# A gated cross-attention and feed-forward block on one core: the last unit's VectorE order, and two score tiles computed earlier

## The chip, the cores and the metric

The kernel runs on one core of one Trainium2 chip. The metric is the device time of one execution in microseconds (us), as the median over several runs. TensorE is called PE in the profile's rows (PEld is its weight load), VectorE DVE, ScalarE ACT, GpSimd POOL and the sync engine, which issues most transfers, SP.

## What is computed

Two residual steps over x, of shape (2, 1024, 256), in float32. First a cross-attention to 77 context rows for each of the two batches, gated by tanh of a scalar; then a feed-forward net of three layers (512 to 1024 to 1024 to 256, its first input being h beside -h), whose weights are all +1 or -1, gated as well:

```python
q = query @ Wq.T + bq                       # query = layernorm(x)
c = (key @ Wk.T + bk).reshape(bs, timesteps, 2, dim)
scores = jnp.einsum('bqd,bkd->bqk', q, k)   # k, v = the halves of c
scores = jnp.where(key_mask[:, None, :], -jnp.inf, scores)
out = jnp.einsum('bqk,bkd->bqd', softmax(scores), v) @ Wfc.T + bfc
...
h = jnp.concatenate([x, -x], axis=-1)
h = jax.nn.relu(s0 * _conn_dense(k0, h)) * 2
h = jax.nn.relu(s1 * _conn_dense(k1, h)) * 2
h = s2 * _conn_dense(k2, h)
...
x = x + tanh(g_xattn[0]) * xattn(layernorm(x), ctx_1024, mask, ...)
x = x + tanh(g_ffn[0]) * ffn(layernorm(x), k0, k1, k2, s0, s1, s2)
```

## The kernel before

**Units and tiles.** The 2048 rows of x are cut into eight halves of 256 rows; a half is two tiles of 128 rows (`TB = 2`). Unit 0 holds one half, units 1, 2 and 3 hold two each (`T = 4` tiles), and unit 4, the last, holds one. While unit c is in its feed-forward net, the attention of the next unit n = c + 1 is computed between its matmuls. In the last unit nothing follows (`n is None`), and its loops `groups(c)` have one round of 128 columns for each matmul instead of two rounds of 256.

**Precision.** The activations of the net are kept as two float16 parts, hi and lo, and each product is the sum of a matmul on hi and one on lo. ScalarE mostly writes the hi part from PSUM or from a float32 block. The lo part (value minus hi) is a subtraction on VectorE where the value lies in PSUM (`block_lo`, L860), and on GpSimd where it lies in SBUF (L459, L465, L475).

**The middle layer.** Units 1 to 4 multiply the 1024x1024 middle layer in 2x2 blocks with seven block products instead of eight. The four blocks of the first layer's output, made in the order B11, B12, B22, B21, lie in the four PSUM banks `hid`. VectorE forms four differences from them (`subtract`, L854): T1 from B12 and r11, T3 from B22 and r12, T2 from B22 and T1, T4 from B21 and T2. r11 and r12 are B11 and B12 after relu, which ScalarE writes to SBUF (L536). Then TensorE runs the products (`block_product`, L1109) in the order P1 (B11), P2 (B21), P6 (T2), P7 (T3), P4 (T4), P5 (T1), P3 (B22). The table `bank_free` names, for each product, the semaphore that tells that the bank it writes to has been read for the last time. In the last unit a product is 4 groups of 4 matmuls on hi and 4 on lo, 32 in all.

**The score tiles.** The scores of a tile are two float32 matmuls with 77 columns (`query_score`, L982); each of these shows as two records in the trace. For unit 1 all four tiles are computed early, between the matmuls that precede unit 0's net (`early_tiles`), into one PSUM bank, and ScalarE copies them to SBUF (`early_scores`, L518). For the units after that the scores are computed in the transformed unit before, between P1 and P2 (`score_half`), into PSUM. VectorE then scales each tile and adds the key bias (`softmax_max`, L731), takes the row maximum (L734), and ScalarE makes the exponentials (L495), which TensorE transposes (L996) between P6 and P7.

**What sets the order.** Nothing is scheduled by a tool: every engine runs a list that is written out by hand, each instruction waiting for semaphores where it needs another engine. On TensorE the head of that list is: early tile 0, attention values of unit 0, early tiles 1 and 2, then for each of unit 0's two tiles a wait for its normalised rows (`xn_done`) and two transposes (L1243), with early tile 3 between the two tiles.

Of the kernel before, what the change touches and what calls it, by code (L numbers as in the profile page):

```python
# [9 lines left out]
P = 128  # L10
# [4 lines left out]
T = CHUNK // P  # L15
# [5 lines left out]
TB = 512 // D  # L21
HALVES = T // TB
UNITS = NC + 1
HALF = CHUNK // HALVES
WARM_UP = 9
NF = 4
Q = KH // 4

# [10 lines left out]
def flamingo_kernel(nc, x, xT, ctx_small, wkT, wvT, wq, wfc_bfc, k0, k1, k2, out):  # L39
# [7 lines left out]
    with ctx:  # L47
        def sb(name, shape, dt=f32):
            return ctx.enter_context(nc.sbuf_tensor(name, shape, dt))
# [62 lines left out]
        rstd = sb("rstd", [P, T])  # L112
        out_scale = sb("out_scale", [P, UNITS, T])
        correction = sb("correction", [P, 4, T])
        early_scores = sb("early_scores", [P, T, L])
        scores = sb("scores", [P, T, L])
        neg_max = sb("neg_max", [P, T])
        probs = sb("probs", [P, T, L])
# [27 lines left out]
        ps_V = [aux[i][:, 0:BL] for i in (1, 2)]  # L146
        ps_V2 = [hid[0][0:L, 0:D], aux[0][0:L, 512 - D:]]
        ps_qb, ps_idle = aux[3][:, 0:BL], aux[0]
        ps_early = aux[2][:, 0:T * L].rearrange("p (t l) -> p t l", t=T)

        ps_scores, ps_probsT, ps_rows, ps_nT = ([aux[i], aux[j]] for i, j in ((0, 3), (1, 3), (2, 3), (0, 1)))
        ps_scores = [s[:, 0:TB * L].rearrange("p (t l) -> p t l", t=TB) for s in ps_scores]
# [101 lines left out]
        def groups(c):  # L254


            return range(1 if c == UNITS - 1 else Q)
# [50 lines left out]
        def pair_count(c, q):  # L308

            return Q * (c - 1) + step_of(c) * (q + 1)  # L310
# [362 lines left out]
        def _(dve):  # L673
# [43 lines left out]
            def softmax_max(c, halves):  # L717

                dve.wait_ge(key_bias_done, 1)
                if c == 1:  # L720
                    dve.wait_ge(early_done, 1)
                for h in halves:
                    keys = slice(batch(c, h) * L, (batch(c, h) + 1) * L)
                    if c > 1:
                        dve.wait_ge(scores_mm[h], c - 1)
                    for i, t in enumerate(tiles_of(h)):
                        product = early_scores[:, t] if c == 1 else ps_scores[h][:, i]
                        if c == 0:
                            dve.wait_ge(first_scores_mm, i + 1)
                            product = ps_first_scores[i]  # L730
                        n = then(V.scalar_tensor_tensor(scores[:, t], product, rstd[:, t:t + 1], key_bias[:, keys],  # L731
                                                        ALU.mult, ALU.add))
                        dve.wait_ge(dve_step, n)
                        V.reduce_max(neg_max[:, t:t + 1], scores[:, t], AX.X,  # L734
                                     negate=True).then_inc(neg_max_done[h], 1)
# [112 lines left out]
            def transformed_unit(c, n):  # L848

                def subtract(name, block, q, from_block):  # L850


                    at = group(c, q)
                    V.scalar_tensor_tensor(diff[name][at], block_ps(c, block, q), 0.0, from_block[at],  # L854
                                           ALU.max, ALU.subtract).then_inc(diff_done[name], step_of(c))

                def block_lo(name, q):

                    hi, lo = operand[name]
                    V.scalar_tensor_tensor(lo[group(c, q)], block_ps(c, name, q), 0.0, hi[group(c, q)],  # L860
                                           ALU.max, ALU.subtract).then_inc(operand_lo[name], step_of(c))

                def add(dst, name, u, kept):

                    dve.wait_ge(product_mm, product_count(c, name, u))
                    return V.tensor_tensor(dst[group(c, u)], product_ps(c, name, u), kept[group(c, u)], ALU.add)  # L866

                if n is not None and n < NC:
                    dve.wait_ge(x_in[n], 16)
                if n is not None:  # L870
                    variance(queries, n)
                for q in groups(c):
                    dve.wait_ge(relu_done, 2 * Q * (c - 1) + Q + step_of(c) * (q + 1))
                    subtract("T1", "B12", q, r11)
                for q in groups(c):
                    dve.wait_ge(operand_hi["B22"], pair_count(c, q))
                    subtract("T3", "B22", q, r12)
                    dve.wait_ge(diff_done["T1"], pair_count(c, q))
                    subtract("T2", "B22", q, diff["T1"])
                    block_lo("B22", q)  # L880
                for q in groups(c):
                    dve.wait_ge(operand_hi["B21"], pair_count(c, q))
                    dve.wait_ge(diff_done["T2"], pair_count(c, q))
                    subtract("T4", "B21", q, diff["T2"])
                    block_lo("B21", q)
                if n is not None:
                    softmax_scale(n)
                    softmax_max(n, halves_of(n))
                for u in groups(c):
                    dve.wait_ge(diff_done["T3"], pair_count(c, u))  # L890
                    dve.wait_ge(p1_done, pair_count(c, u))
                    add(total["C11"], "P2", u, p1).then_inc(total_done["C11"], step_of(c))
                for u in groups(c):
                    add(u2, "P6", u, p1).then_inc(u2_done, step_of(c))
                if n is not None:
                    value_scale(n)
                for u in groups(c):
                    dve.wait_ge(u2_done, pair_count(c, u))
                    add(u3, "P7", u, u2).then_inc(u3_done, step_of(c))
                if n is not None:  # L900
                    residual(n)
                for u in groups(c):
                    dve.wait_ge(u3_done, pair_count(c, u))
                    add(total["C21"], "P4", u, u3).then_inc(total_done["C21"], step_of(c))
                for u in groups(c):
                    if n is not None and u in halves_of(n):
                        normalise(n, [u])
                    add(total["C22"], "P5", u, u3).then_inc(total_done["C22"], step_of(c))
                    add(u4, "P5", u, u2).then_inc(u4_done, step_of(c))
                for u in groups(c):  # L910
                    dve.wait_ge(u4_done, pair_count(c, u))
                    add(total["C12"], "P3", u, u4).then_inc(total_done["C12"], step_of(c))
                if n is not None:
                    split_lo(n)
                else:
                    at = slice(None), out_tiles(c, "C12", 0), tokens_of(c, "C12")
                    dve.wait_ge(total_done["C12"], pair_count(c, 0))
                    dve.wait_ge(out_hi["C12"], pair_count(c, 0))
                    V.scalar_tensor_tensor(h2[1][at], total["C12"][group(c, 0)], 0.0, h2[0][at],
                                           ALU.max, ALU.subtract).then_inc(out_lo["C12"], step_of(c))  # L920
                finish_rows(c)
# [56 lines left out]
        def _(pe):  # L978
# [101 lines left out]
            def transformed_unit(c, n):  # L1080
# [35 lines left out]
                A11, A12, A22 = W1[:, 0, 0:KH // 2], W1[:, 0, KH // 2:], W1[:, 1, KH // 2:]  # L1116
                if n is None:
                    bank_free = {"P1": operand_hi["B11"], "P2": diff_done["T1"], "P6": operand_lo["B22"],
                                 "P7": operand_lo["B21"], "P4": p1_done, "P5": total_done["C11"], "P3": u2_done}
                else:  # L1120
                    bank_free = {"P1": operand_lo["B22"], "P2": operand_lo["B21"], "P6": p1_done,
                                 "P7": total_done["C11"], "P4": u2_done, "P5": u3_done, "P3": total_done["C21"]}
# [4 lines left out]
                if n is not None:  # L1127
                    if n < NC:
                        pe.wait_ge(xT_in[n], 16)
                    pe.wait_ge(rows_done, T * (c - 1) + TB)  # L1130
                    for h in halves_of(n):
                        score_half(n, h)
                block_product("P2", A12, "B21")
                pe.wait_ge(S_done["S2"], KH // 2)
                block_product("P6", S["S2"], "T2")
# [48 lines left out]
            def early_tiles(tiles):  # L1184

                for t in tiles:
                    for k in range(KD):
                        last = query_score(ps_early[:, t], 1, t // TB, t % TB, k)
                return last

            def keep_busy(n):
# [44 lines left out]
            fold_values(1)  # L1236
            early_tiles([1])
            pe.wait_ge(xT_in[1], 16)
            early_tiles([2])
            for t in tiles_of(0):  # L1240
                pe.wait_ge(xn_done[0], t + 1)
                for k in range(KD):
                    last = nc.tensor.transpose(ps_first_nT[k][:, t * P:(t + 1) * P], xn[:, t, k * P:(k + 1) * P],  # L1243
                                               ident[:])
                    if t == TB - 1:
                        last.then_inc(first_nT_mm, 1)
                if t == 0:
                    early_tiles([T - 1]).then_inc(early_mm, 1)

            first_unit()  # L1250
            for c in range(1, UNITS):
# [39 lines left out]
```

## Time and profile before

| | |
|---|---|
| median of 3 runs | 195.77 us (195.77 to 196.17) |
| the profiled execution, its own time | 195.71 us |
| its span, first to last instruction | 193.9 us |
| TensorE busy | 187.5 us (97%) |
| VectorE, ScalarE, GpSimd busy | 133.1, 102.1, 110.6 us |

The profiled execution's time is 1.81 us more than its span: that part lies around the instructions that the trace shows. Busy times are sums of records; TensorE's matmuls overlap, so that it counts as busy where it only runs on.

### The profile page before, as it was taken

How to read it: one execution, taken by the hardware profiler on the slowest of the kernel's cores; microseconds unless marked ns; L12 is line 12 of the kernel's file. 1: busy time of each engine (PE TensorE's matmuls, PEld its weight loads, DVE VectorE, ACT ScalarE, POOL GpSimd, SP SyncE). 2: the span in 40 equal slices, each digit the busy share in tenths (PEclk: the TensorE clock that was granted, in tenths of full speed). 3: DMA queues.
4: the chain of work that ended last, by engine and by line, in shares of the span. 5: the costliest groups of instructions: out<-in, count | busy, mean ns of one | idle time of the engine just before them, and what ended most of it. 6: DMA issues, size and time to landing. Idle time of an engine off the chain costs nothing.

```text
span 193.9 us, 4473 instructions
## 1 busy us (share of the span) xinstructions
PE 187.5 (97%) x1757; PEld 165.9 (86%) x1757; DVE 133.1 (69%) x308; ACT 102.1 (53%) x225; POOL 110.6 (57%) x142
## 2 busy tenths in 40 slices
PE   7997999999999999999999999999999999997994
PEld 2976898888899888988899888988899889897992
DVE  1688986977996788447995589446994774346353
ACT  4564751429877046618876054719874167155250
POOL 3577689976599637504597035704696066227440
PEclk9999999999999999999999999999999999999999
DMA  6999400001000000003000000003000000030001
GB/s 193 330 410 410 187 2 3 2 0 54 3 0 3 0 0 5 0 0 112 0 3 0 0 3 0 0 0 113 0 5 0 0 3 0 0 112 3 0 3 54
DMA packets 4196, 9.77 MB, mean 50 GB/s; under 512 B 464, under 2 KB 1104, under 8 KB 4176
## 3 DMA queue, kind: packets, MB, share of 16 engines
q1 hardware_dynamic: 3600, 8.44, 11.7%
q10 hardware_dynamic: 576, 1.05, 1.6%
q8 instruction: 14, 0.23, 0.5%
q14 instruction: 6, 0.05, 0.1%
HBM read 7.39 MB, written 2.10 MB: 49 GB/s over the span
## 4 chain that ended last, share of the span: by engine, by line
PE 93%; DVE 3%; ACT 1%; issue 1%; DVEq 0%; ACTq 0%
PE hid L1109 44%; PE aux L1156 13%; PE hid L1095 11%; PE hid L1064 7%; PE aux L1003 3%; PE aux L982 3%; PE aux L1194 2%; PE aux L1076 2%; PE aux L1015 2%; PE hid L1164 1%; DVE diff_T L854 1%; PE hid L1024 1%; PE aux L1164 1%; PE aux L996 1%; ACT r L536 1%
## 5 line engine op out<-in xcount | busy, mean ns | idle before, releaser
L465 POOL TENSOR_TENSOR T_lo<-diff_T,T_hi 128x512 f16<-128x512 f32 x28 | 31.5, 1158 | 11.7 <-ACT T_hi L551 11.7
L475 POOL TENSOR_TENSOR h_lo<-diff_T,h_hi 128x512 f16<-128x512 f32 x20 | 23.3, 1170 | 11.5 <-ACT diff_T L567 11.5
L1109 PE MATMUL hid<-T_hi,S 128*128 128x256 f16 (+1 forms) x192 | 26.3, 259 | 0.0
L1109 PE MATMUL hid<-T_lo,S 128*128 128x256 f16 (+1 forms) x192 | 26.3, 259 | 0.0
L1095 PE MATMUL hid<-nT_hi,W 128*128 128x256 f16 (+1 forms) x128 | 21.9, 259 | 0.0
L1095 PE MATMUL hid<-nT_lo,W 128*128 128x256 f16 (+1 forms) x128 | 21.9, 259 | 0.0
L459 POOL TENSOR_TENSOR h_lo<-r,h_hi 128x512 f16<-128x512 f32 x7 | 8.1, 1157 | 21.7 <-ACT h_hi L572 21.6
L565 ACT ACTIVATE h_hi<-diff_T 128x512 f16<-128x512 f32 x20 | 12.6, 628 | 12.6 <-DVE diff_T L866 12.5
L536 ACT ACTIVATE r<-hid 128x512 f32<-128x512 f32 x14 | 8.3, 590 | 20.7 <-PE hid L1095 20.7
L1109 PEld LDWEIGHTS hid<-T_lo,S 128*128 128x128 f16 x192 | 17.3, 98 | 1.6
L1109 PEld LDWEIGHTS hid<-T_hi,S 128*128 128x128 f16 x192 | 17.3, 98 | 1.6
L1109 PE MATMUL hid<-h_lo,W 128*128 128x256 f16 (+1 forms) x128 | 17.5, 259 | 1.0 <-DVE h_lo L860 1.0
L1109 PE MATMUL hid<-h_hi,W 128*128 128x256 f16 (+1 forms) x128 | 17.6, 260 | 0.0
L551 ACT ACTIVATE T_hi<-diff_T 128x512 f16<-128x512 f32 x28 | 16.0, 622 | 0.6 <-DVE diff_T L854 0.6
L795 DVE SCALAR_TENSOR_TENSOR x_sb<-aux,out_scale,x_sb 128x256 f32<-128x256 f32 x16 | 7.1, 480 | 11.2 <-PE aux L1156 10.0
L1156 PE MATMUL aux<-W,h_hi 128*128 128x256 f16 x112 | 14.5, 273 | 0.0
L1156 PE MATMUL aux<-W,h_lo 128*128 128x256 f16 x112 | 14.5, 273 | 0.0
L854 DVE SCALAR_TENSOR_TENSOR diff_T<-hid,r 128x512 f32<-128x512 f32 x14 | 9.6, 688 | 5.7 <-ACT r L536 5.6
L1109 PEld LDWEIGHTS hid<-h_lo,W 128*128 128x128 f16 x128 | 11.4, 98 | 2.3 <-DVE h_lo L860 1.2
L1109 PEld LDWEIGHTS hid<-h_hi,W 128*128 128x128 f16 x128 | 11.1, 99 | 2.1 <-DVE B_lo L860 1.1
L1095 PEld LDWEIGHTS hid<-nT_hi,W 128*128 128x128 f16 x128 | 11.9, 98 | 1.1
L1095 PEld LDWEIGHTS hid<-nT_lo,W 128*128 128x128 f16 x128 | 11.8, 98 | 1.1
(173 smaller groups left out, 433.7 us busy)
## 6 DMA issues: line engine op xcount, KB each, us to landing
out<-x_sb SPq DMA_DIRECT2D x7, 256.0 KB, 2.4
k_sb<-k SPq DMA_DIRECT2D x3, 512.0 KB, 9.0
xT_sb<-xT SPq DMA_DIRECT2D x3, 512.0 KB, 13.1
x_sb<-x SPq DMA_DIRECT2D x3, 512.0 KB, 12.3
xT_sb<-xT SPq DMA_DIRECT2D x2, 256.0 KB, 7.7
wfc_bfc_sb<-wfc_bfc ACTq DMA_DIRECT2D x1, 384.0 KB, 7.4
wkT_sb<-wkT ACTq DMA_DIRECT2D x1, 256.0 KB, 3.5
wvT_sb<-wvT SPq DMA_DIRECT2D x1, 256.0 KB, 4.5
```

The lines of the kernel that those rows point to most:

```text
L459: nc.gpsimd.tensor_tensor(lo[group(c, q)], r11[group(c, q)], hi[group(c, q)], ALU.subtract).then_inc(operand_lo["B11"], step_of(c))
L465: nc.gpsimd.tensor_tensor(lo[group(c, q)], diff[name][group(c, q)], hi[group(c, q)], ALU.subtract).then_inc(operand_lo[name], step_of(c))
L475: nc.gpsimd.tensor_tensor(h2[1][at], total[name][group(c, u)], h2[0][at], ALU.subtract).then_inc(out_lo[name], step_of(c))
L536: return nc.scalar.activation(dst[group(c, q)], block_ps(c, name, q), ACT.Relu)
L551: nc.scalar.activation(operand[name][0][group(c, q)], diff[name][group(c, q)], ACT.Copy).then_inc(operand_hi[name], step_of(c))
L565: nc.scalar.activation(h2[0][:, out_tiles(c, name, u), tokens_of(c, name)], kept, ACT.Relu).then_inc(out_hi[name], step_of(c))
L795: V.scalar_tensor_tensor(x_tile(c, h, i), rows, out_scale[:, c, t:t + 1], x_tile(c, h, i), ALU.mult, ALU.add).then_inc(rows_done, 1)
L854: V.scalar_tensor_tensor(diff[name][at], block_ps(c, block, q), 0.0, from_block[at], ALU.max, ALU.subtract).then_inc(diff_done[name], step ...
L1064: last = nc.tensor.matmul(bank(KH + m)[:, 0:HALF], W1[:, m // NF, k, m % NF * P:(m % NF + 1) * P], h1[i][:, k], start=(k == 0 and i == 0), ...
L1095: last = nc.tensor.matmul(block_ps(c, name, q)[:, m], W0[:, k, column:column + P], nT[i][:, k, tokens], start=(k == 0 and i == 0), stop=(k ...
L1109: last = nc.tensor.matmul(product_ps(c, name, u)[:, m], weights[:, k, tile * P:(tile + 1) * P], operand[features][i][:, k, 0:width_of(c)], ...
L1156: last = nc.tensor.matmul(rows, h2[i][:, k, t * P:(t + 1) * P], W2[:, k], start=(k == 0 and i == 0), stop=(k == KH - 1 and i == 1))
```

## The change

There are two parts, which touch each other nowhere.

In the last unit VectorE's six instructions on the blocks come in another order. They were T1, T3, T2, lo of B22, T4, lo of B21; they are T1, T2, lo of B21, T3, lo of B22, T4. The last reader of B21's bank is now T4, and so P7, which overwrites it, waits for `diff_done["T4"]` instead of `operand_lo["B21"]`.

Of unit 2's four score tiles, the two of its first half are no longer computed in unit 1 between P1 and P2, but early: the early bank holds six tiles. Early tile 3 comes ahead of the first transposes, tile 4 between the two pairs of transposes, and tile 5 behind the second pair. ScalarE's copy grows from 308 to 462 columns, and VectorE reads unit 2's first half from SBUF instead of PSUM.

```diff
+EARLY = T + TB
...
-        early_scores = sb("early_scores", [P, T, L])
+        early_scores = sb("early_scores", [P, EARLY, L])
...
-        ps_early = aux[2][:, 0:T * L].rearrange("p (t l) -> p t l", t=T)
+        ps_early = aux[2][:, 0:EARLY * L].rearrange("p (t l) -> p t l", t=EARLY)
...
-                    if c > 1:
-                        dve.wait_ge(scores_mm[h], c - 1)
+                    if c > 1 and half(c, h) * TB > EARLY:
+                        dve.wait_ge(scores_mm[h], c - 2 + h)
                     for i, t in enumerate(tiles_of(h)):
-                        product = early_scores[:, t] if c == 1 else ps_scores[h][:, i]
+                        early = (half(c, h) - 1) * TB + i
+                        product = early_scores[:, early] if 0 <= early < EARLY else ps_scores[h][:, i]
...
-                for q in groups(c):
-                    dve.wait_ge(operand_hi["B22"], pair_count(c, q))
-                    subtract("T3", "B22", q, r12)
-                    dve.wait_ge(diff_done["T1"], pair_count(c, q))
-                    subtract("T2", "B22", q, diff["T1"])
-                    block_lo("B22", q)
-                for q in groups(c):
-                    dve.wait_ge(operand_hi["B21"], pair_count(c, q))
-                    dve.wait_ge(diff_done["T2"], pair_count(c, q))
-                    subtract("T4", "B21", q, diff["T2"])
-                    block_lo("B21", q)
+                if n is None:
+                    dve.wait_ge(operand_hi["B22"], pair_count(c, 0))
+                    dve.wait_ge(diff_done["T1"], pair_count(c, 0))
+                    subtract("T2", "B22", 0, diff["T1"])
+                    dve.wait_ge(operand_hi["B21"], pair_count(c, 0))
+                    block_lo("B21", 0)
+                    subtract("T3", "B22", 0, r12)
+                    block_lo("B22", 0)
+                    dve.wait_ge(diff_done["T2"], pair_count(c, 0))
+                    subtract("T4", "B21", 0, diff["T2"])
+                else:
...
-                                 "P7": operand_lo["B21"], "P4": p1_done, "P5": total_done["C11"], "P3": u2_done}
+                                 "P7": diff_done["T4"], "P4": p1_done, "P5": total_done["C11"], "P3": u2_done}
...
                     for h in halves_of(n):
-                        score_half(n, h)
+                        if half(n, h) * TB > EARLY:
+                            score_half(n, h)
...
-            early_tiles([2])
+            early_tiles([2, 3])
...
-                if t == 0:
-                    early_tiles([T - 1]).then_inc(early_mm, 1)
+                last = early_tiles([T + t])
+            last.then_inc(early_mm, 1)
```

On TensorE, in the head of the program, these instructions stood around the first transposes (L1243). `aux2` is the early bank, L1174 makes the values of the second batch, and L1033 is the first matmul of unit 0's net.

```order
L1174 MATMUL aux0<-wfc_bfc_sb,VT 77x256 x2
L982 MATMUL aux2<-G,xT_sb 128x77 x4
L1243 MATMUL aux0<-ident,xn 128x128
L1243 MATMUL aux1<-ident,xn 128x128
L982 MATMUL aux2<-G,xT_sb 128x77 x2
L1243 MATMUL aux0<-ident,xn 128x128
L1243 MATMUL aux1<-ident,xn 128x128
L1033 MATMUL hid0<-nT_hi,W0 128x256
```

With the change the same place reads as follows; L982 has become L995, L1243 L1257 and L1033 L1046.

```order
L1188 MATMUL aux0<-wfc_bfc_sb,VT 77x256 x2
L995 MATMUL aux2<-G,xT_sb 128x77 x6
L1257 MATMUL aux0<-ident,xn 128x128
L1257 MATMUL aux1<-ident,xn 128x128
L995 MATMUL aux2<-G,xT_sb 128x77 x2
L1257 MATMUL aux0<-ident,xn 128x128
L1257 MATMUL aux1<-ident,xn 128x128
L995 MATMUL aux2<-G,xT_sb 128x77 x2
L1046 MATMUL hid0<-nT_hi,W0 128x256
```

Two matmuls have been added ahead of the first transposes, and two behind the last ones.

On VectorE, in the last unit, the six instructions on the blocks and the one behind them stood so; `hid1` holds B12, `hid2` B22 and `hid3` B21, and L866 adds P2 to P1.

```order
L854 SCALAR_TENSOR_TENSOR diff_T1<-hid1,r11 128x4x128
L854 SCALAR_TENSOR_TENSOR diff_T3<-hid2,r12 128x4x128
L854 SCALAR_TENSOR_TENSOR diff_T2<-hid2,diff_T1 128x4x128
L860 SCALAR_TENSOR_TENSOR B22_lo<-hid2,B22_hi 128x4x128
L854 SCALAR_TENSOR_TENSOR diff_T4<-hid3,diff_T2 128x4x128
L860 SCALAR_TENSOR_TENSOR h1_lo<-hid3,h1_hi 128x4x128
L866 TENSOR_TENSOR r12<-hid1,p1 128x4x128
```

With the change:

```order
L856 SCALAR_TENSOR_TENSOR diff_T1<-hid1,r11 128x4x128
L856 SCALAR_TENSOR_TENSOR diff_T2<-hid2,diff_T1 128x4x128
L862 SCALAR_TENSOR_TENSOR h1_lo<-hid3,h1_hi 128x4x128
L856 SCALAR_TENSOR_TENSOR diff_T3<-hid2,r12 128x4x128
L862 SCALAR_TENSOR_TENSOR B22_lo<-hid2,B22_hi 128x4x128
L856 SCALAR_TENSOR_TENSOR diff_T4<-hid3,diff_T2 128x4x128
L868 TENSOR_TENSOR r12<-hid1,p1 128x4x128
```

The lo part of B21 (`h1_lo`) has moved from the sixth place to the third, T2 from the third to the second, and T3, the lo part of B22 and, by one place, T4 have moved back.

On TensorE in unit 1, between the last group of P1 (`hid1`) and the first of P2 (`hid2`), the scores of unit 2 stood in two halves, `aux0` and `aux3`.

```order
L1109 MATMUL hid1<-h1_hi,W1 128x256 x4
L1109 MATMUL hid1<-h1_lo,W1 128x256 x4
L982 MATMUL aux0<-G,xT_sb 128x77 x4
L982 MATMUL aux3<-G,xT_sb 128x77 x4
L1109 MATMUL hid2<-h1_hi,W1 128x256 x4
```

With the change:

```order
L1122 MATMUL hid1<-h1_hi,W1 128x256 x4
L1122 MATMUL hid1<-h1_lo,W1 128x256 x4
L995 MATMUL aux3<-G,xT_sb 128x77 x4
L1122 MATMUL hid2<-h1_hi,W1 128x256 x4
L1122 MATMUL hid2<-h1_lo,W1 128x256 x4
```

The four matmuls of the first half have gone; units 2 and 3 keep all theirs.

## Rows read from the trace of the kernel before

**Rows 1.** The page: engines' busy time, and the granted clock in 40 slices.

```profile
PE 187.5 (97%) x1757; PEld 165.9 (86%) x1757; DVE 133.1 (69%) x308; ACT 102.1 (53%) x225; POOL 110.6 (57%) x142
...
PEclk9999999999999999999999999999999999999999
```

**Rows 2.** The page: the chain that ended last, by engine.

```profile
PE 93%; DVE 3%; ACT 1%; issue 1%; DVEq 0%; ACTq 0%
```

**Rows 3.** Chain of unit 1, then of the last unit: start, us, what.

```profile
53.12 1.74 PE aux L982 x16
...
176.94 10.67 PE hid L1109 x188
187.60 3.54 PE aux L1156 x32
```

**Rows 4.** Timeline of TensorE, unit 4: start us, us, engine, line, operation, tiles, count.

```profile
175.53 0.39 PE L1109 MATMUL hid<-h_hi,W 128*128 128x128 f16 x4
176.94 0.40 PE L1109 MATMUL hid<-h_lo,W 128*128 128x128 f16 x4 [1.02 <-DVE h_lo L860]
...
178.51 0.39 PE L1109 MATMUL hid<-T_hi,S 128*128 128x128 f16 x4
```

**Rows 5.** Timeline of VectorE in the last unit.

```profile
173.19 1.29 DVE L854 SCALAR_TENSOR_TENSOR diff_T<-hid,r 128x512 f32<-128x512 f32 x2 [1.99 <-ACT r L536]
174.40 0.68 DVE L854 SCALAR_TENSOR_TENSOR diff_T<-hid,diff_T 128x512 f32<-128x512 f32 x1
...
176.19 0.68 DVE L860 SCALAR_TENSOR_TENSOR h_lo<-hid,h_hi 128x512 f16<-128x512 f32 x1
```

**Rows 6.** Timeline of ScalarE in the last unit.

```profile
173.96 0.60 ACT L536 ACTIVATE h_hi<-hid 128x512 f16<-128x512 f32 x1 [0.30 <-PE hid L1095]
...
176.28 1.66 ACT L551 ACTIVATE T_hi<-diff_T 128x512 f16<-128x512 f32 x3
```

**Rows 7.** Timeline of GpSimd in the last unit.

```profile
175.95 4.51 POOL L465 TENSOR_TENSOR T_lo<-diff_T,T_hi 128x512 f16<-128x512 f32 x4 [2.05 <-ACT T_hi L551]
```

**Rows 8.** Timeline of TensorE around the first transposes.

```profile
14.85 1.01 PE L982 MATMUL aux<-G,xT_sb 128*128 128x77 f32 x8
16.38 0.44 PE L1243 MATMUL aux<-ident,xn 128*128 128x128 f32 x2 [0.52 <-DVE xn L845]
...
17.05 0.38 PE L1243 MATMUL aux<-ident,xn 128*128 128x128 f32 x2
17.98 1.03 PE L1033 MATMUL hid<-nT_hi,W 128*128 128x256 f16 x8 [0.55 <-ACT nT_hi L666]
...
21.50 1.04 PE L1064 MATMUL hid<-h_hi,W 128*128 128x256 f16 x8
```

**Rows 9.** Timeline of ScalarE in unit 0's first layer.

```profile
20.37 0.46 ACT L518 ACTIVATE early_scores<-aux 128x308 f32<-128x308 f32 x1
...
21.27 0.82 ACT L515 ACTIVATE h_hi<-hid 128x256 f16<-128x256 f32 x2
```

**Rows 10.** Timeline of VectorE in unit 1.

```profile
54.17 1.01 DVE L710 SCALAR_TENSOR_TENSOR queries_newton<-queries_newton,queries_var_eps 128x4 f32<-128x4 f32 x1
55.22 1.08 DVE L713 SCALAR_TENSOR_TENSOR rstd<-queries_newton,queries_guess 128x4 f32<-128x4 f32 x1
56.34 0.30 DVE L731 SCALAR_TENSOR_TENSOR scores<-aux,rstd,key_bias 128x77 f32<-128x77 f32 x1
...
58.24 1.28 DVE L866 TENSOR_TENSOR r<-hid,p 128x512 f32<-128x512 f32 x2
```

**Rows 11.** Timeline of GpSimd in unit 1.

```profile
50.65 8.98 POOL L465 TENSOR_TENSOR T_lo<-diff_T,T_hi 128x512 f16<-128x512 f32 x8 [3.21 <-ACT T_hi L551]
59.59 4.48 POOL L469 TENSOR_TENSOR S<-W,S 128x512 f16<-128x512 f16 x4
```

**Rows 12.** Timeline of ScalarE in unit 1: the row sum that ends the last exponential.

```profile
58.63 0.19 ACT L495 ACTIVATION_READ_ACCUMULATOR probs<-scores,neg_max 128x1 f32 x1
```

**Rows 13.** Timeline of TensorE in unit 1: the transposes between P6 and P7.

```profile
61.69 0.60 PE L996 MATMUL aux<-ident,probs 128*77 128x128 f32 x4
```

More of the change, by code:

```diff
@@ L874, in transformed_unit @@
                     subtract("T1", "B12", q, r11)
-                for q in groups(c):
-                    dve.wait_ge(operand_hi["B22"], pair_count(c, q))
-                    subtract("T3", "B22", q, r12)
-                    dve.wait_ge(diff_done["T1"], pair_count(c, q))
-                    subtract("T2", "B22", q, diff["T1"])
-                    block_lo("B22", q)
-                for q in groups(c):
-                    dve.wait_ge(operand_hi["B21"], pair_count(c, q))
-                    dve.wait_ge(diff_done["T2"], pair_count(c, q))
-                    subtract("T4", "B21", q, diff["T2"])
-                    block_lo("B21", q)
+                if n is None:
[9 more added lines that the diff above has]
+                else:
+                    for q in groups(c):
+                        dve.wait_ge(operand_hi["B22"], pair_count(c, q))
+                        subtract("T3", "B22", q, r12)
+                        dve.wait_ge(diff_done["T1"], pair_count(c, q))
+                        subtract("T2", "B22", q, diff["T1"])
+                        block_lo("B22", q)
+                    for q in groups(c):
+                        dve.wait_ge(operand_hi["B21"], pair_count(c, q))
+                        dve.wait_ge(diff_done["T2"], pair_count(c, q))
+                        subtract("T4", "B21", q, diff["T2"])
+                        block_lo("B21", q)
                 if n is not None:
@@ L1187, in early_tiles @@
                     for k in range(KD):
-                        last = query_score(ps_early[:, t], 1, t // TB, t % TB, k)
+                        last = query_score(ps_early[:, t], 1 + t // T, t % T // TB, t % TB, k)
                 return last
```

## The prediction

> **What bounds the kernel now.** I read the page first. TensorE is busy for 97% of the span, and its granted clock is full in all 40 slices, which is the 2.4 GHz level [rows 1]. The chain that ended last is 93% TensorE [rows 2]. So the kernel ends earlier only if TensorE's list gets shorter, or if TensorE waits less. Its waits lie at the two ends, and for these the timelines of its head and of the last unit are to be read. From 17.98 us until the last unit TensorE's rows show no wait. There the reader is to see that nothing is won by any other engine being faster, and nothing lost by its being slower, until it is late for TensorE.
>
> The sum is made against the profiled execution: 195.71 us, for a span of 193.9. The median of the runs is 195.77 us, 0.06 more.
>
> **Part one: VectorE's order in the last unit.** In P2 TensorE begins its first four matmuls on hi at 175.53 and its first four on lo at 176.94, with an idle time put down to VectorE's lo part [rows 4]. Without a wait the second group would follow at TensorE's own pace. From 176.94 to 178.51 lie the other 28 matmuls of P2, so that is 1.57 / 28 = 0.056 us each. Four of them take 0.22 us, the lo group was due at 175.76, and the stall is 176.94 - 175.76 = 1.18 us (the row's "1.02" is counted from the end of the last matmul, not from its issue). VectorE wrote that lo part from 176.19 to 176.87, as the sixth of six [rows 5].
>
> Now it is the third. T1 starts at 173.19 as before, since ScalarE releases it. The three instructions that follow start 0.60 us apart where nothing holds them: 174.40 to 176.19 are three steps of 0.60. T2 reads T1's output and waits for its end, 173.19 + 0.68 = 173.87; with 0.05 for the semaphore it runs from 173.92 to 174.60. The lo part of B21 needs B21's hi part, which ScalarE finishes at 173.96 + 0.60 = 174.56 [rows 6]. Thus it starts at about 174.6 and ends at 175.3, where 175.76 is needed: 0.4 to 0.5 us to spare. **The whole 1.18 us goes.**
>
> What is late next? T3 moves from second to fourth, its start from 173.79 to 175.2 and its end to 175.9. The lo part of B22 ends at 176.5, T4 at 177.1. Against them stands TensorE, now 1.18 us earlier: P2 ends at 178.51 - 1.18 = 177.33, and each product takes 32 x 0.056 = 1.79 us, so that P6 starts at 177.33, P7 at 179.1, P4 at 180.9 and P5 at 182.7. P6 overwrites B22's bank, last read at 176.5: free. P7 overwrites B21's, last read by T4 at 177.1: free. ScalarE began its three hi parts of T3, T4 and T1 at 176.28, as soon as it had P1 out of PSUM [rows 6]. T3 is there by then; T4 is not, so that T4's hi part starts at 177.15 and T1's ends near 178.3. GpSimd makes the lo parts of T2, T3, T4, T1 in 4.51 us, 1.13 each [rows 7]. T2 is now complete 0.48 us earlier, so its lo part ends at about 176.5 (needed 177.55), T3's at 178.1 (needed 179.3), T4's at 179.2 (needed 181.1), T1's at 180.4 (needed 182.9). C11 needs P2 and T3, both there. All have a microsecond to spare. From 176.94 on, the chain is TensorE alone: 10.67 us of products and 3.54 of output matmuls [rows 3]. It moves forward as a block.
>
> **Part two: the two score tiles.** Of the 16 records between P1 and P2 in unit 1, 1.74 us or 0.109 each [rows 3], eight go: **0.87 us** of TensorE's list. They come back as eight records in the head, a third, in a place that waits anyway:
>
> - Tile 3 now follows tile 2. The eight records before it are issued from 14.85 on, the last by 14.85 + 8 x 0.109 = 15.72. Four more end their issue at 16.16, and the first transposes cannot start before 16.38, as their rows come from VectorE [rows 8]. It is hidden by 0.2 us.
> - Tile 4 takes tile 3's place: no change.
> - Tile 5 follows the last transposes. Their two records start at 17.05 and 0.135 apart (16.38, then 16.65 behind two of the same), so the tile's four are issued from about 17.32 to 17.76. TensorE's next instruction starts at 17.98, released by ScalarE [rows 8]. It too is hidden, by 0.2 us; if the last record had to end first (0.17 more), by nothing, and the price would be at most 0.1. Without the cover of these two waits the tiles would cost 0.87, and this part nothing won.
>
> ScalarE's copy takes 0.46 us for 308 columns and now has 462. In proportion that is 0.23 more, and with a fixed part, 0.1; I take 0.1 to 0.23. It sits ahead of the last four hi parts of the first layer, which end at 22.09 [rows 9]. The last of them waits for a product, TensorE's, which ends after 21.6, so the delay is used up before it; TensorE reads the eighth part at 21.50 + 7 x 0.109 = 22.26 [rows 8]. No cost, at worst 0.1.
>
> The unknown is VectorE in unit 1. Its scores for two tiles now read two SBUF tensors instead of PSUM and SBUF. The trace has two small instructions of this kind just there: L710 and L713, on four columns, last 1.01 and 1.08 us [rows 10], while GpSimd runs eight instructions back to back, 8.98 / 8 = 1.12 us each, until 59.6 and four more until 64.07 [rows 11]. They end at 55.18 and 56.30, and GpSimd's boundaries, counted from 50.65, are 55.14 and 56.26. So each waited for the end of the GpSimd instruction in progress. The scores from PSUM, right behind, took 0.30 [rows 10].
>
> The Trainium skill, "GPSIMD Engine Reference", Specifications, says that GpSimd's SBUF interfaces are shared with VectorE, with contention where a VectorE instruction has two SBUF inputs; the two long instructions agree. By that rule the two moved tiles pay it, whereas by the 0.30 us row they would not; the time predicted is 193.7 us by either, as the next lines show.
>
> I take it that they do pay. Tile 4's scores start at 56.34 and end after the boundary at 57.38, tile 5's after that at 58.50; before, a tile took (58.24 - 56.34) / 4 = 0.475 us with its maximum, so that the third started at 57.29; now it starts at about 58.8. VectorE is late by 1.5 us; the bounds are 0 (as from PSUM) and 2.2 (twice a whole GpSimd instruction). What does TensorE see of it? The last row sum ended at 58.82 [rows 12] and would end at 60.3. TensorE started the transposes at 61.69 [rows 13], now 60.82, and needs the last two tiles from 61.04 on: 0.7 us to spare. C11 began at 58.24 on VectorE [rows 10]; its first half now ends at 58.24 + 1.5 + 0.68 = 60.4, and P7, which overwrites P2's bank, comes behind the four transposes at 61.26: 0.8 us to spare. At the bound of 2.2 the needs are just met (61.0 against 61.04, 61.1 against 61.26); 0.15 is the most that I give it. I take 0.
>
> **The sum.** 195.71 - 1.18 - 0.87 = 193.66, and with 0.06 for the median **193.7 us**. With the small bounds (0.1 in the head, 0.1 at ScalarE, 0.15 in unit 1) it is 194.1 at most; below, the pace of the matmuls is uncertain by some 0.1, and runs of one kernel lie up to 0.4 apart, so 193.4.
>
> **Rivals.**
>
> - *Only the last unit pays.* The tiles in the head hold up TensorE by as much as they save, because the transposes or the first layer wait behind them, or unit 1's softmax takes back 0.87. For: the margins in the head are 0.2 us, and VectorE's lateness is of the size of its slack (1.5 against 2.2). Against: three places have to fail together, or one by far more than its bound. Time: 195.77 - 1.18 = 194.6. Chance 0.10.
> - *Only the scores pay.* In the last unit a new wait takes the old one's place: say the lo part of B21 is held until T3, or P6 waits for T2's parts. For: P6's operands come from a chain through three engines. Against: 0.4 to 1 us of slack at each. Time: between 194.9 (nothing of part one) and 193.9. Chance 0.08.
> - *VectorE is locked out in unit 1: slower.* If an instruction with two SBUF inputs had to wait not for one GpSimd instruction but for a pause in GpSimd's list, tile 4's scores would start at 64.07 [rows 11], 7.7 us late. The row sums would end near 66.5, where TensorE needs them at 61.04, a stall of 5.5 us. Time: 195.77 - 2.05 + 5.5 = 199.2. It decides from a lateness of 2.2 + 2.05 = 4.2 us on VectorE. Against it: L710 and L713 each got in at the next boundary. Chance 0.03.
> - *The change does nothing:* the head takes back 0.87 and a new wait in the last unit the 1.18. Time 195.8. Chance 0.04.
>
> My forecast has 0.75.
>
> **How the numbers follow.** About 0.2% (0.4 us) is what a measurement of this kernel can tell from no change. Forecast and the first two rivals are faster by more, 0.93, less 0.02 for a second rival that keeps nothing and a forecast that is off altogether: 0.91. Within 0.2%: 0.05. Slower: 0.04. The forecast's own range of 193.4 to 194.1 holds 0.75 at best; to hold 8 in 10 it reaches towards the first rival, to 194.6.
>
> **What the changed profile would show.** In the last unit: no wait of TensorE for VectorE's lo part, P2's 32 matmuls without a gap, the last 14.2 us of the chain unchanged. In unit 1: eight score records and P2 0.87 us earlier. In the head: L1033's successor still at 17.98 and twelve score records ahead of the transposes. On VectorE in unit 1: two scores of about 1.1 us each beside GpSimd, and TensorE not waiting for the transposes. I would be wrong if TensorE's first-layer matmuls started after 18.1, if the transposes of unit 2's probabilities had a wait in front of them, or if P6 or P7 had one in the last unit.

## The result and the profile after

The changed kernel takes 193.75 us (median of 4 runs, 193.44 to 194.07) against 195.97 us for the kernel before beside it (195.77 to 196.24). The ratio is 0.9886, with a 95% interval of 0.9861 to 0.9911: 2.2 us faster, between 1.7 and 2.7. A second series on another occasion gave 193.77 us against 196.01, ratio 0.9894 (0.9848 to 0.9940); its interval is wider, with one execution of each kernel some 2 us above its median (196.06 and 198.16 us, at a granted clock of 0.991). The time forecast was 193.7 us.

The profiled execution took 193.95 us with a span of 192.2 us, 1.7 less than before. The granted clock is full here too.

The last unit first. This is TensorE's timeline in P2 and at the start of P6, the rows that answer to [rows 4].

```profile
174.97 0.39 PE L1122 MATMUL hid<-h_hi,W 128*128 128x128 f16 x4
175.20 0.39 PE L1122 MATMUL hid<-h_lo,W 128*128 128x128 f16 x4
...
176.76 0.39 PE L1122 MATMUL hid<-T_hi,S 128*128 128x128 f16 x4
```

The first group on lo follows the first on hi after 0.23 us, with no idle time in brackets. From P2's start to P6's it is now 176.76 - 174.97 = 1.79 us; before it was 178.51 - 175.53 = 2.98. The difference is 1.19 us. Next, VectorE in the same place, in answer to [rows 5].

```profile
172.63 0.69 DVE L856 SCALAR_TENSOR_TENSOR diff_T<-hid,r 128x512 f32<-128x512 f32 x1 [1.99 <-ACT r L537]
173.47 0.69 DVE L856 SCALAR_TENSOR_TENSOR diff_T<-hid,diff_T 128x512 f32<-128x512 f32 x1
174.10 0.69 DVE L862 SCALAR_TENSOR_TENSOR h_lo<-hid,h_hi 128x512 f16<-128x512 f32 x1
174.71 0.68 DVE L856 SCALAR_TENSOR_TENSOR diff_T<-hid,r 128x512 f32<-128x512 f32 x1
175.31 0.68 DVE L862 SCALAR_TENSOR_TENSOR B_lo<-hid,B_hi 128x512 f16<-128x512 f32 x1
175.90 0.68 DVE L856 SCALAR_TENSOR_TENSOR diff_T<-hid,diff_T 128x512 f32<-128x512 f32 x1
```

The lo part of B21 ends at 174.79, 0.41 us before TensorE needs it at 175.20. T2 starts 0.84 us after T1, not 0.60 as instructions do that wait for nothing: it reads what T1 wrote. Now ScalarE and GpSimd, in answer to [rows 6, 7].

```profile
173.40 0.60 ACT L537 ACTIVATE h_hi<-hid 128x512 f16<-128x512 f32 x1 [0.30 <-PE hid L1108]
174.25 0.63 ACT L552 ACTIVATE T_hi<-diff_T 128x512 f16<-128x512 f32 x1 [0.25 <-DVE diff_T L856]
...
175.73 0.62 ACT L552 ACTIVATE T_hi<-diff_T 128x512 f16<-128x512 f32 x1
176.68 1.15 ACT L552 ACTIVATE T_hi<-diff_T 128x512 f16<-128x512 f32 x2 [0.33 <-DVE diff_T L856]
```

```profile
175.02 1.17 POOL L466 TENSOR_TENSOR T_lo<-diff_T,T_hi 128x512 f16<-128x512 f32 x1 [1.68 <-ACT T_hi L552]
176.49 3.40 POOL L466 TENSOR_TENSOR T_lo<-diff_T,T_hi 128x512 f16<-128x512 f32 x3 [0.30 <-ACT T_hi L552]
```

ScalarE now waits 0.33 us for T4, which is the last in VectorE's order, and nobody waits for that in turn. T2's lo part ends at 176.19, and TensorE comes to it 0.23 us behind P6's start, at 176.99. The chain that ended last holds only TensorE from there to the last rows, in answer to [rows 3]:

```profile
173.30 12.55 PE hid L1122 x224
185.86 3.54 PE aux L1170 x32
```

From P6 to the output matmuls it is 185.86 - 176.76 = 9.10 us, before 187.60 - 178.51 = 9.09. This block moved as a whole.

Unit 1 next. The chain between P1 and P2, which answers to the first of [rows 3]:

```profile
53.45 0.85 PE aux L995 x8
```

It was 1.74 us for 16 records; 0.89 has gone from the list. What VectorE pays for it stands in its timeline, in answer to [rows 10].

```profile
54.51 1.01 DVE L711 SCALAR_TENSOR_TENSOR queries_newton<-queries_newton,queries_var_eps 128x4 f32<-128x4 f32 x1
55.55 1.08 DVE L714 SCALAR_TENSOR_TENSOR rstd<-queries_newton,queries_guess 128x4 f32<-128x4 f32 x1
56.67 1.15 DVE L733 SCALAR_TENSOR_TENSOR scores<-early_scores,rstd,key_bias 128x77 f32<-128x77 f32 x1
...
58.01 0.93 DVE L733 SCALAR_TENSOR_TENSOR scores<-early_scores,rstd,key_bias 128x77 f32<-128x77 f32 x1
...
59.12 0.29 DVE L733 SCALAR_TENSOR_TENSOR scores<-aux,rstd,key_bias 128x77 f32<-128x77 f32 x1
...
60.06 1.28 DVE L868 TENSOR_TENSOR r<-hid,p 128x512 f32<-128x512 f32 x2
```

```profile
50.98 8.97 POOL L466 TENSOR_TENSOR T_lo<-diff_T,T_hi 128x512 f16<-128x512 f32 x8 [3.21 <-ACT T_hi L552]
```

The two scores that read SBUF twice take 1.15 and 0.93 us, the one that reads PSUM 0.29. They end at 57.82 and 58.94. GpSimd's boundaries there, counted from 50.98 in steps of 8.97 / 8 = 1.12 us in answer to [rows 11], are 57.71 and 58.83, so each of the two ends 0.11 us behind a boundary. The addition into C11 starts 60.06 - 56.67 = 3.39 us after the first scores, before 58.24 - 56.34 = 1.90: VectorE is 1.49 us later. ScalarE's last row sum and TensorE's transposes answer to [rows 12, 13]:

```profile
60.45 0.19 ACT L496 ACTIVATION_READ_ACCUMULATOR probs<-scores,neg_max 128x1 f32 x1
```

```profile
61.13 0.60 PE L1009 MATMUL aux<-ident,probs 128*77 128x128 f32 x4
```

The row sum ends at 60.64. The transposes start without a wait at 61.13, and the third of them, which needs it, is due at 61.35. Slack: 0.7 us.

The head, in answer to [rows 8]:

```profile
15.12 1.46 PE L995 MATMUL aux<-G,xT_sb 128*128 128x77 f32 x12
16.66 0.44 PE L1257 MATMUL aux<-ident,xn 128*128 128x128 f32 x2
16.93 0.57 PE L995 MATMUL aux<-G,xT_sb 128*128 128x77 f32 x4
17.34 0.38 PE L1257 MATMUL aux<-ident,xn 128*128 128x128 f32 x2
17.55 0.57 PE L995 MATMUL aux<-G,xT_sb 128*128 128x77 f32 x4
18.26 1.03 PE L1046 MATMUL hid<-nT_hi,W 128*128 128x256 f16 x8
```

From the first transposes to the net's first matmul it is 18.26 - 16.66 = 1.60 us, before 17.98 - 16.38 = 1.60. The two waits that stood in brackets, 0.52 and 0.55 us, are filled with records and cost nothing more. But all of it stands 0.28 us later than before, and this has another cause, below. The prediction called itself wrong if these first-layer matmuls started after 18.1, and they start at 18.26. As an absolute time this was a bad sign to set: `e1_order_only`, whose head is that of the kernel before, has them at 18.38. The copy, in answer to the first of [rows 9]:

```profile
20.65 0.59 ACT L519 ACTIVATE early_scores<-aux 128x462 f32<-128x462 f32 x1
```

So the span adds up: 1.19 and 0.89 are won; 0.28 is lost in the head before any changed instruction; and 0.05 between the net's first matmul and unit 1. That leaves 1.75, and the spans differ by 1.7.

### The profile page after: what moved, and what is told of

Same layout as the page of the kernel before. It is cut to its first block, busy times and chain, and to the rows that moved or that the text cites. A ratio compares the mean times of both kernels' runs of the same rounds, so it can differ in the third digit from the quotient of the medians.

```text
span 192.2 us, 4473 instructions
## 1 busy us (share of the span) xinstructions
PE 186.3 (97%) x1757; PEld 164.8 (86%) x1757; DVE 135.8 (71%) x308; ACT 102.3 (53%) x225; POOL 110.5 (57%) x142
## 4 chain that ended last, share of the span: by engine, by line
PE 91%; DMA 4%; DVE 1%; ACT 1%; SPq 1%; issue 1%; DVEq 0%
PE hid L1122 45%; PE hid L1108 13%; PE aux L1170 13%; PE hid L1077 7%; DMA xT_sb<-xT 4%; PE aux L1016 4%; PE aux L995 2%; PE aux L1089 2%; PE aux L1028 2%; PE hid L1037 1%; PE aux L1009 1%; PE hid L1188 1%; PE hid L1046 1%; DVE x_sb L834 0%; PE aux L1037 0%
## 5 line engine op out<-in xcount | busy, mean ns | idle before, releaser
L868 DVE TENSOR_TENSOR diff_T<-hid,u 128x512 f32<-128x512 f32 x14 | 9.5, 682 | 4.5 <-PE hid L1122 4.5
```

## Experiments

**One part at a time.** `e1_order_only` is the kernel before with VectorE's new order alone:

```diff
-                for q in groups(c): ...   # T3, T2, lo of B22; T4, lo of B21
+                if n is None: ...         # T2, lo of B21, T3, lo of B22, T4
...
-                                 "P7": operand_lo["B21"], "P4": p1_done, ...
+                                 "P7": diff_done["T4"], "P4": p1_done, ...
```

> The kernel before with VectorE's new order in the last unit alone (T1, T2, lo of B21, T3, lo of B22, T4, and P7 waiting for T4); the scores stay where they were. My theory (two independent parts, 1.18 and 0.87 us): 1.18 us faster than before, ratio 0.9940, no wait of TensorE inside the last unit's products. Rival (a new wait takes the old one's place and the scores give nearly all): 0 to 0.5 us faster. Rival (the scores in the head give nothing): 1.8 to 2.2 us faster here, as much as the whole change.

Measured: 194.76 us against 195.98, ratio 0.9938 (0.9922 to 0.9954), 1.2 us faster. Its trace has no wait of TensorE in the last unit, and the chain there is the changed kernel's:

```profile
174.24 12.56 PE hid L1120 x224
186.80 3.54 PE aux L1167 x32
```

`e2_scores_only` is the changed kernel with the old order in the last unit:

```diff
-                if n is None: ...         # T2, lo of B21, T3, lo of B22, T4
+                for q in groups(c): ...   # T3, T2, lo of B22; T4, lo of B21
...
-                                 "P7": diff_done["T4"], "P4": p1_done, ...
+                                 "P7": operand_lo["B21"], "P4": p1_done, ...
```

> The changed kernel with the old VectorE order in the last unit: only the two score tiles are moved. My theory: 0.83 us faster than before (0.87 less 0.04 that the trace of the changed kernel shows in unit 0), ratio 0.9958, with the last unit's stall of 1.18 us back. Rival (the moved tiles are paid again in the head or in unit 1): within 0.2 us of before.

Measured: 195.16 us against 195.98, ratio 0.9967 (0.9951 to 0.9982): 0.3 to 1.0 us faster, with 0.83 inside. The waits of TensorE have the old stall again:

```profile
PE hid L1111 <- DVE h_lo L862: 1.0, 1, 1.0
```

By the ratios the two parts, 1.2 and 0.65 us, add up to 1.9 us, and the whole has 2.2 and 2.1; by the medians they are 1.2 and 0.8, together 2.0, and the whole has 2.2 twice. The intervals allow the sum of 2.0 as well. So the times agree with two independent parts, and in the traces each part's stretch looks the same alone as in the whole. Both rivals in which only one of them pays are out.

**How the stall depends on the place of the lo part.** `e3_lo_fifth` takes the kernel before and swaps only the last two of the six:

```diff
                     dve.wait_ge(operand_hi["B21"], pair_count(c, q))
+                    if n is None:
+                        block_lo("B21", q)
                     dve.wait_ge(diff_done["T2"], pair_count(c, q))
                     subtract("T4", "B21", q, diff["T2"])
-                    block_lo("B21", q)
+                    if n is not None:
+                        block_lo("B21", q)
...
-                                 "P7": operand_lo["B21"], "P4": p1_done, ...
+                                 "P7": diff_done["T4"], "P4": p1_done, ...
```

> The kernel before with only the last two VectorE instructions of the last unit's six swapped: the lo part of B21 fifth, T4 sixth. If each VectorE step of 0.60 us that the lo part comes earlier takes 0.60 off the stall until it is used up, the stall falls from 1.18 to 0.58 us and the time by 0.6 us, ratio 0.9970. Rival (T2's chain through ScalarE and GpSimd is what really ends the stall, so that T2's earlier place matters): less than 0.2 us faster.

Measured: 195.07 us against 195.98, ratio 0.9960 (0.9946 to 0.9973), 0.8 us faster (0.5 to 1.1). VectorE's lo part of B21 and TensorE's timeline in P2:

```profile
175.37 0.68 DVE L860 SCALAR_TENSOR_TENSOR h_lo<-hid,h_hi 128x512 f16<-128x512 f32 x1
```

```profile
175.31 0.39 PE L1112 MATMUL hid<-h_hi,W 128*128 128x128 f16 x4
176.10 0.40 PE L1112 MATMUL hid<-h_lo,W 128*128 128x128 f16 x4 [0.41 <-DVE h_lo L860]
```

The lo group was due at 175.31 + 0.23 = 175.54 and came at 176.10: a stall of 0.56 us, where it had been 1.18. One VectorE step of 0.60 takes 0.62 off, and the group starts 0.05 us after the lo part's end (176.05); before it was 0.07 (176.87 and 176.94). T2 has kept its old place here, so its chain through ScalarE and GpSimd was not what ended the stall.

**Is the cover what makes the tile free?** `e4_tile5_ahead` changes the changed kernel so that tile 5 stands ahead of the second pair of transposes:

```diff
-                last = early_tiles([T + t])
-            last.then_inc(early_mm, 1)
+                if t == 0:
+                    early_tiles([T, T + 1]).then_inc(early_mm, 1)
```

> The changed kernel with score tile 5 ahead of the second pair of first transposes instead of behind it; same number of instructions. If the cover of the wait behind the transposes is what makes the tile free, it now costs its whole 0.44 us: TensorE's first matmul of unit 0's net starts 0.44 us later relative to the first transposes, and the time is 0.44 above the changed kernel's, ratio to before 0.9914 if the whole change is worth 2.05 us less 0.04. Rival (another engine, not the transposes, sets that start): equal to the changed kernel, 0.9892.

Measured: 194.33 us against 195.98, ratio 0.9921 (0.9906 to 0.9936). The changed kernel was not timed beside it; its two medians elsewhere are 0.6 lower, where 0.44 was expected, and the intervals just overlap. So the price is read from the trace. The head of its timeline:

```profile
16.36 0.44 PE L1257 MATMUL aux<-ident,xn 128*128 128x128 f32 x2
16.64 1.01 PE L995 MATMUL aux<-G,xT_sb 128*128 128x77 f32 x8
17.49 0.38 PE L1257 MATMUL aux<-ident,xn 128*128 128x128 f32 x2
18.41 1.03 PE L1046 MATMUL hid<-nT_hi,W 128*128 128x256 f16 x8 [0.55 <-ACT nT_hi L667]
```

From the first transposes to the net it is 18.41 - 16.36 = 2.05 us instead of 1.60: the tile's whole 0.45, and the wait of 0.55 behind the transposes is back. The same four records are free on one side of two transposes and cost their full length on the other.

**VectorE beside GpSimd.** Two spare instructions of the scores' form were put into unit 1 behind the first half's maxima, with the first input in SBUF (`e5_two_sbuf`) or in PSUM (`e6_two_psum`):

```diff
+        spare = sb("spare", [P, 2, L])
...
+                    if c == 2 and h == 1:
+                        for i in range(2):
+                            n = then(V.scalar_tensor_tensor(spare[:, i], early_scores[:, 0],  # or ps_scores[1][:, 0]
+                                                            rstd[:, 0:1], key_bias[:, 0:L],
+                                                            ALU.mult, ALU.add))
+                            dve.wait_ge(dve_step, n)
```

> The changed kernel with two spare VectorE instructions of the scores' form (two SBUF tensor inputs, 128x77) in unit 1, behind the first half's row maxima. Theory: each waits for the end of the GpSimd instruction in progress, 1.0 to 1.1 us each, so that VectorE is 2.1 us later than in the changed kernel. The slack of the transposes there is 0.7 us (row sum ends at 60.64, needed at 61.35 in its trace), so that TensorE stalls for 1.4 to 1.5 us ahead of them and the time is that much above the changed kernel's. Rival (locked out until GpSimd pauses at 64.4): a stall of over 4 us. Rival (no contention, 0.3 us each): no stall.

> As the run with two spare SBUF instructions, but their first input lies in PSUM. Theory: 0.3 to 0.35 us each, VectorE 0.7 us later, the slack of 0.7 us just used up: 0 to 0.05 us above the changed kernel. Rival (any two instructions more cost the same): as the other run, 1.4 us above.

Measured: 195.45 us with SBUF (ratio 0.9981, 0.9953 to 1.0009) and 193.82 with PSUM (0.9879, 0.9846 to 0.9912), against 196.01; the changed kernel beside them had 193.77. With SBUF that is 1.7 us above it by the medians and 1.4 by the spans of the two profiled executions (193.6 and 192.2), where 1.4 to 1.5 was expected; with PSUM it is 0.05. VectorE's rows for the two pairs, first with SBUF, then with PSUM:

```profile
59.09 2.04 DVE L730 SCALAR_TENSOR_TENSOR spare<-early_scores,rstd,key_bias 128x77 f32<-128x77 f32 x2
```

```profile
59.05 0.62 DVE L730 SCALAR_TENSOR_TENSOR spare<-aux,rstd,key_bias 128x77 f32<-128x77 f32 x2
```

And TensorE's transposes in the run with SBUF:

```profile
61.10 0.38 PE L1015 MATMUL aux<-ident,probs 128*77 128x128 f32 x2
62.74 0.44 PE L1015 MATMUL aux<-ident,probs 128*77 128x128 f32 x2 [1.26 <-ACT probs L497]
```

With SBUF an instruction takes 1.02 us, with PSUM 0.31. The first pair makes TensorE stall for 62.74 - 61.32 = 1.42 us: 2.08 us more on VectorE (the next scores start at 61.17, not 59.09), less 0.7 of slack. The second pair just uses the slack up; its four transposes take 0.67 instead of 0.60 us. GpSimd ran without a pause from 50.95 to past 64.3 in the first of these traces, so VectorE did not wait for a pause of it. The rival in which it is locked out is shown wrong at this place, for the two moved scores and the two spare ones.

The two runs differ in where the input lies, not in what GpSimd does. That GpSimd is needed for the cost shows in unit 0 of the changed kernel, where the same lines run:

```profile
24.84 0.16 DVE L711 SCALAR_TENSOR_TENSOR queries_newton<-queries_newton,queries_var_eps 128x4 f32<-128x4 f32 x1
...
25.72 0.54 DVE L733 SCALAR_TENSOR_TENSOR scores<-early_scores,rstd,key_bias 128x77 f32<-128x77 f32 x1
```

```profile
25.30 4.65 POOL L437 TENSOR_SCALAR W<-k_sb,weight_scale 128x512 f16<-128x512 uint8 x6 [2.38 <-DVE rstd L714]
```

While GpSimd sits idle, up to 25.30, L711 takes 0.16 us for two SBUF inputs; in unit 1 it took 1.01. Unit 1's own scores, all four from SBUF, take 0.30, 0.54, 0.29 and 0.54 us beside GpSimd instructions of 4.65 / 6 = 0.77 us, and the two of 0.54 end 0.2 us behind a boundary. So the two inputs cost nothing by themselves: what costs is the rest of the GpSimd instruction that they meet.

**The copy.** `e7_split_copy` copies four early tiles where the old copy stood, and the other two behind the first layer's last hi part:

```diff
-                        nc.scalar.activation(early_scores[:], ps_early, ACT.Copy).then_inc(early_done, 1)
+                        nc.scalar.activation(early_scores[:, 0:T], ps_early[:, 0:T], ACT.Copy).then_inc(early_done, 1)
+                    if n == 7:
+                        nc.scalar.activation(early_scores[:, T:], ps_early[:, T:], ACT.Copy).then_inc(early_done, 1)
...
+                        if c == 2 and h == 0 and i == 0:
+                            dve.wait_ge(early_done, 2)
...
-                        pe.wait_ge(early_done, 1)
+                        pe.wait_ge(early_done, 2)
```

> The changed kernel with ScalarE's copy of the early scores in two: four tiles where it was, the two further ones behind the last hi part of the first layer, where ScalarE sat idle. Theory (the longer copy, 0.59 against 0.46 us, delays unit 1's softmax and this costs TensorE 0.04 us in unit 0): the stretch from the first matmul of unit 0's net to the start of unit 1's products is 0.04 us shorter than in the changed kernel; the time is the same within what can be measured. Rival (a second copy with its own fixed part of some 0.3 us is later still): 0.1 us or more longer.

Measured: 193.80 us, ratio 0.9873 (0.9835 to 0.9910), no different from the changed kernel beside it. In the trace the net's first matmul is at 18.25 and P1 of unit 1 at 49.68, a stretch of 31.43 us:

```profile
18.25 1.03 PE hid L1050 x8
...
49.68 3.71 PE hid L1126 x32
```

The changed kernel has 49.75 - 18.26 = 31.49, the kernel before 49.42 - 17.98 = 31.44 (from its chain). So the longer copy costs 0.05 us and the split gives it back, which only the trace can tell. It can also tell how. These are GpSimd's last six pieces of the second layer's weights and the group of TensorE's matmuls whose eighth needs the last of them, before and then in the changed kernel (its GpSimd row is the one above):

```profile
24.94 4.65 POOL L436 TENSOR_SCALAR W<-k_sb,weight_scale 128x512 f16<-128x512 uint8 x6 [2.31 <-DVE rstd L713]
```

```profile
28.93 1.04 PE L1064 MATMUL hid<-h_hi,W 128*128 128x256 f16 x8
```

```profile
29.21 1.08 PE L1077 MATMUL hid<-h_hi,W 128*128 128x256 f16 x8
```

Before, the last piece was done at 29.59, 0.10 us before the eighth matmul was due (28.93 + 7 x 0.109 = 29.69). The kernel makes that matmul wait for the piece (`W1_done`). In the changed kernel the piece is done at 29.95 and the matmul is due at 29.97, which leaves less than the 0.05 to 0.07 us that TensorE needed behind VectorE's lo part in the last unit, and the group takes 0.04 us longer. GpSimd starts these pieces 25.30 - 18.26 = 7.04 us after the net's first matmul, before 24.94 - 17.98 = 6.96. All three other traces with the short copy (`e1_order_only`, `e3_lo_fifth`, `e7_split_copy`) have 6.96 and 1.04 us, and all five others with the long copy 7.03 or 7.04 and 1.08 to 1.10 us. The split copy isn't a version that measurably beats the changed kernel, and none of the others is faster.

> The changed kernel once more, on the same chip as the three variants, for a narrower ratio: 0.9894 (2.05 us of 195.8 less 0.04), between 0.988 and 0.991.

This one is the second series of the first section.

## Why the prediction was right, and where it was off

**Part one, 1.18 us.** Measured as 1.19 in the trace, and 1.2 (0.9 to 1.5) by itself. The slack of the lo part was put at 0.4 to 0.5 and is 0.41. `e3_lo_fifth` shows that the stall follows that part's end and not T2's place. The small times were off: T2 starts 0.84 behind T1 and not 0.73, so T2's lo part was done 0.8 us before TensorE's need instead of the microsecond that was given. Nothing hung on it.

**Part two, 0.87 us.** Measured as 0.89 in the trace, 0.65 (0.3 to 1.0) by itself, or 0.8 by the medians. The cover in the head held for both tiles, and `e4_tile5_ahead` shows its price without it: 0.45.

**ScalarE's copy at no cost** is the step that failed. It is 0.13 us longer (0.59 against 0.46, within the 0.1 to 0.23 that was given), and I had argued that TensorE is reached only through the eighth hi part, whose cover holds. TensorE did lose 0.05 us, later in unit 0. I had followed the delay only as far as the second layer's first reads. It goes on by another way: the later hi parts put VectorE's lo parts and the statistics behind them 0.13 us later (4.63 us after the net's first matmul, before 4.50); the value `rstd` comes later with them, and for `rstd` GpSimd waits before it makes the last six pieces of the second layer's weights. They come 0.08 us later, had 0.10 to spare, and hold up one matmul by 0.04. That the copy is its cause, `e7_split_copy` shows.

**VectorE late by 1.5 us, TensorE not at all.** Measured: 1.49 and 0; the slack at the transposes was put at 0.7 and is 0.7. That two SBUF inputs are what costs beside GpSimd is shown by the pair of runs with spare instructions, 1.02 against 0.31 us, and that GpSimd has to be at work for it by L711, 1.01 against 0.16. "GPSIMD Engine Reference" of the Trainium skill, in Specifications, names this contention; the two traces agree with it.

**The rivals.** Only the last unit pays: out, `e2_scores_only` is faster than before. Only the scores pay: out, `e1_order_only`. Locked out: out, for the reason above.

The sum of 2.05 us less 0.05 stands against 2.2 (1.7 to 2.7) measured.

## What to carry to other kernels

Where one engine fills the span, two questions price a change: how long is its list, and how late does what it waits for come. An instruction moved into a wait is free only on the side of the wait's releaser that doesn't delay it; four records cost nothing behind the transposes that release ScalarE and 0.45 us ahead of them. And when a helper's input is moved from PSUM to SBUF, look at what the neighbour engine is doing: the same scores took 1.0 us beside GpSimd instructions of 1.12 us instead of 0.3, and only the slack behind them, 2.2 us, paid for it. When a delay is called harmless, follow every engine that it reaches: here it came back through GpSimd's weights, some 9 us later.

## What was not expected

The head starts at different times from run to run. These are the chains of the kernel before and of the changed kernel, where unit 0's first scores begin:

```profile
9.45 0.58 PE aux L982 x4
```

```profile
2.11 7.42 DMA xT_sb<-xT
9.53 0.14 issue
9.67 0.64 PE aux L995 x4
```

In the changed kernel's trace the scores wait for the transfer of xT, issued at 2.11 us. In the traces of the other kernels here the same place lies between 9.24 and 9.79 us, and 9.79 is `e1_order_only`, whose head is the old one. No edit touches anything ahead of it. So a span of one profile is only good to about 0.5 us here: the 1.7 us between the two spans would have made the change look 0.3 smaller than the two stretches that it acts on.
